# A second written order of the same steps in a two-layer graph kernel

**Profiler page.** The page is one execution under the profiler, slowest core; times in us unless marked ns, Lnnn a source line. Parts: engine busy times, 40 slices in busy tenths (PEclk is TensorE's granted clock), DMA queues, the critical chain, the costliest instruction groups (busy, mean ns, idle before and its releaser), DMA issues. The chain is left out here.

```text
span 1443.8 us, 29108 instructions
## 1 busy us (share of the span) xinstructions
PE 1136.1 (79%) x11217; PEld 830.0 (57%) x11217; DVE 1085.2 (75%) x1964; ACT 698.4 (48%) x1387; POOL 845.1 (59%) x1120
## 2 busy tenths in 40 slices
PE   5968897898969889889878878678888886676653
PEld 4857675675747566657555556555666564454320
DVE  3232496998867878989877887779788989898870
ACT  1323565655553636645465535645357545455321
POOL 0475557644776486775675668745678357720154
PEclk9966898999987989799988988889889997598755
DMA  4645535462523653444424434253334423112000
GB/s 137 225 142 169 189 105 182 136 199 74 180 90 99 182 185 94 155 133 134 137 79 134 137 105 142 80 185 101 138 97 127 157 63 108 43 57 67 0 16 15
DMA packets 124660, 173.22 MB, mean 120 GB/s; under 512 B 62272, under 2 KB 63056, under 8 KB 124496
## 3 DMA queue, kind: packets, MB, share of 16 engines
q1 hardware_dynamic: 105728, 123.16, 28.6%
q0 software_dynamic: 17408, 47.24, 8.8%
q10 hardware_dynamic: 1360, 0.74, 0.2%
HBM read 119.64 MB, written 51.46 MB: 119 GB/s over the span
## 5 line engine op out<-in xcount | busy, mean ns | idle before, releaser
L585 PE MATMUL psL<-H0A,AT 128*128 128x65 f32 x2048 | 289.8, 305 | 18.2 <-issue 9.3
L585 PEld LDWEIGHTS psL<-H0A,AT 128*128 128x128 f32 x2048 | 278.6, 220 | 31.9 <-issue 29.8
L596 PE MATMUL psT<-UM,NEIT 128*128 128x512 f16 (+3 forms) x1024 | 186.7, 326 | 39.3 <-POOL NEIT L1491 25.1
L1324 DVE TENSOR_TENSOR HUB<-HUB 128x1472 f32<-128x1472 f32 (+6 forms) x224 | 185.8, 829 | 27.4 <-ACT HUB L1005 24.7
L673 PE MATMUL psG<-OHB,HL 128*64 128x256 f16 (+1 forms) x2560 | 173.9, 297 | 38.8 <-DVE OHB L1242 24.5
L1629 POOL DMA_INDIRECT rows<-VR,IDX x128 | 162.6, 1270 | 71.2 <-issue 33.5
L682 PE MATMUL psG<-OHB,HL 128*64 128x384 f16 (+5 forms) x2048 | 183.0, 325 | 16.4 <-DVE OHB L1253 13.7
L1325 DVE TENSOR_TENSOR HUB<-HUB 128x1472 f32<-128x1472 f32 (+6 forms) x224 | 186.4, 832 | 0.0
L673 PEld LDWEIGHTS psG<-OHB,HL 128*64 128x64 f16 x2560 | 145.8, 123 | 64.1 <-DVE OHB L1242 29.7
L1671 POOL DMA_INDIRECT out<-FR x128 | 149.2, 1166 | 39.4 <-issue 36.4
L596 PEld LDWEIGHTS psT<-UM,NEIT 128*128 128x128 f16 x1024 | 95.0, 107 | 127.0 <-issue 36.5
(11 more groups left out here) (151 smaller groups left out, 1831.7 us busy)
## 6 DMA issues: line engine op xcount, KB each, us to landing
AT<-in_adjt SPq DMA_DIRECT2D x128, 512.0 KB
RR<-rows SPq DMA_DIRECT2D x128, 288.0 KB
HB<-rows SPq DMA_DIRECT2D x16, 328.0 KB
FR<-rows SPq DMA_DIRECT2D x16, 272.0 KB, 3.9
X<-in_x SPq DMA_DIRECT2D x16, 256.0 KB, 3.9
h<-VR SPq DMA_DIRECT2D x16, 256.0 KB
rows<-VR,IDX POOLq DMA_INDIRECT x128
out<-FR POOLq DMA_INDIRECT x128
```

The lines of the kernel that those rows point to most:

```text
L585: m = e.matmul(ps["L"][:, 65 * t:65 * t + 65], AT[:, n % RING, kk, t * P:t * P + P], H0A[:, T * b + 2 * kp + kk, :], start=(kp == kk == t ...
L596: m = e.matmul(o[:, kk * P:COLS], half(t // 4)[:, at:at + P], UM[:, 0:COLS - kk * P], start=(kk == 0), stop=(kk == 3), skip_group_check=True)
L1324: e.tensor_tensor(b0, a0, a1, ALU.max)
```

**Timings so far.**

| | before |
|---|---|
| median of 3 runs | 1434.89 us (1431.55 to 1438.48) |
| the profiled execution: time, span | 1445.59 us, 1443.8 us |
| mean granted TensorE clock | 0.844 |
| TensorE matmul busy | 1136.1 us (79%) |
| VectorE busy | 1085.2 us (75%) |
| GpSimd busy | 845.1 us (59%) |
| ScalarE busy | 698.4 us (48%) |
| HBM traffic over the span | 119 GB/s |

**Reference program.**

```python
h = jnp.maximum(_layernorm(x), 0.0)
deg = jnp.clip(jnp.sum(adj, axis=2, keepdims=True), 1.0, None)
x = x + jnp.matmul(adj / deg, h)
h = jnp.maximum(_layernorm(x), 0.0)
# layer 1
neigh = (adj_ > 0) & ~eye
rank = jnp.cumsum(ni, axis=-1) - ni
rem = neigh & (sk > 1) & (rank % sk == sk - 1) & mask[:, :, None]
rem = rem | jnp.swapaxes(rem, 1, 2)
nd = jnp.where(rem, 0.0, adj_) > 0
s = jnp.sort(jnp.where(nd[..., None], h[:, None, :, :], jnp.inf), axis=2)
for tau, w in zip((0.25, 0.5, 0.75), (0.25, 0.5, 0.25)):
    pos = tau * jnp.maximum(nv - 1, 0)
    ...
    agg = agg + w * (v_lo + frac * (v_hi - v_lo))
x = x + (jax.nn.relu((h + agg) @ W1 + b1) @ W2 + b2) * mask[..., None]
```

**Modification.** The 2880 letters of `ORDER` are put into another sequence. Each letter occurs as often as before, and the steps behind each letter keep their order among themselves. No other line changes. Nearly all of the string differs; its beginning, one line of the middle and its end are shown, and in the last two lines of each the last merge steps (t), hub coefficient steps (p), weighing steps (Q) and output steps (E, O) can be seen.

```diff
--- before.py
+++ after.py
 ORDER = (
-    "XnMnnUAMMMDWDDUDDAMAMAWRDDADMAUAMDADDUDDRANUUMANDDWNADDgUUUUDUAMMMkDSSSSDSSDMMUSDSDRAUMUWAUhADAMRDDl"
...
-    "NpJdteQTAUWdtaDNdDtDQdemtdmcDmDDDmNDJgQbnmQWdetefAFFdmDLtLDVUeUmFDJntDQtQcdnAMtQttidkmmSKcQtdSSKtQAS"
...
-    "EBcecKFdcrKmddeEcFemOeKmdddFcdKKmFFOmetcKFmdmcEtvdKvtFoQmmQtmdtppKtQVFFQQtQEdQmeLtQtQLdQtQKmteVQteEQ"
-    "JtEtOEEEJGtpGJQtEppLQtEJLLtJtLQQQLttLLLtttQtttttQQaQQOQQQpppEEEEEEELEEOfEEOfLLLL"
+    "nnMMMMXnWAAUDDDMUDMUDAADWDAMDUMRAAARDDDDUDADDADDDNAMMWgNUNUUUUMkMSUDDUUUUUAhMSSSSMSSDSDDDRADMMWDADDD"
...
+    "LmDtQmFdRKDWtQJeFdNiDDmtQaQdDNmAUdQAHetLDeQcdtmONDmteXQgdQtLnfmDDLFUQDdtnQpUQcmepMUnKbdpQkLpMQFdmFLK"
...
+    "dQcFmFFdQdeQdmcmEKmeEmeKKdKFEEemFdFddcdmdEcetVVKemcKFmFccFmmdKttvvoKLtmpFKtQQtQEtOFQdptEdFmetQQtppGd"
+    "QmQtdeEmtptKmepQLtGpQpEJJtLQQJEQQtEJaQttJQtQtQttttQtLttttQfQQQOQQQEEEEEEEEEEOELO"
 )
```

More of the change, by code:

```diff
@@ L39 @@
-    "LdmLAQtednQmadQcndnUTkmeUSSFdSQtMcbSSFFdUQVKLtLtcQtpiQQMSMMKQUVRSQmBSAdcQFmQHDEedcAFKcdMAUADFUmmderT"
-    "dKAKmMEtWmeDddDMDKBcLdmEieDEmDDFFAFKemLDDDDFDdmKEtcADtddcFmvrDDRvUMFeELEogdmmeEdDDthmmcFEKAlNLMFtkpt"
-    "NEEpLcFMNMtFQGUUcWQAQSSDheUDLtlSDSLLMASSSQtSpDFQKFRQQUccMUHALJQtFQtUDdFFMdMMtQttmLApGmJQtDmdQcFOORtX"
-    "NpJdteQTAUWdtaDNdDtDQdemtdmcDmDDDmNDJgQbnmQWdetefAFFdmDLtLDVUeUmFDJntDQtQcdnAMtQttidkmmSKcQtdSSKtQAS"
-    "ApQMFFLpLMUcBUpfdSMQcQUSFQdmmHQEeSSdeRAAmEdtmcdFrdWLmAFdDbeDMmUEmDcEAKLLTUKKKDDmFceeLFdDEMcFiEEmDMtd"
@@ L44 @@
[L44 to L53, removed]
@@ L54 @@
-    "MFEFFrRmmEeedDLDEFLENccKtNLgmNEkSdLSvtSvoEFmSpFdKmmSpdebKpEKKtQQetQdQdtiemmQtpQpJGLFtQQtKSpJtQQQJQtc"
-    "cFtFQQtcFQStJcthtFtlFGptpFtFFJdtddQmctmmQetcQdmdcmtQtttdtetFmmQtdFecQmddeFmHQdmmFQQSdQeFcmdFTmdmKadQ"
-    "EBcecKFdcrKmddeEcFemOeKmdddFcdKKmFFOmetcKFmdmcEtvdKvtFoQmmQtmdtppKtQVFFQQtQEdQmeLtQtQLdQtQKmteVQteEQ"
-    "JtEtOEEEJGtpGJQtEppLQtEJLLtJtLQQQLttLLLtttQtttttQQaQQOQQQpppEEEEEEELEEOfEEOfLLLL"
+    "nnMMMMXnWAAUDDDMUDMUDAADWDAMDUMRAAARDDDDUDADDADDDNAMMWgNUNUUUUMkMSUDDUUUUUAhMSSSSMSSDSDDDRADMMWDADDD"
@@ new lines @@
+    "DDAAlRNDUHDTUAbDDNiDgNBkUMXnnUMHSbSAMSfhSMSUSSSDUrWcDAMUDDnlTBUMrAiLfMFUDWRAADMULAADUAVDRDDLDADDcNFD"
+    "FLLLUDDDDgccNFFcFMkMdFFFMNmLMASUScWhmdeAmdASdFFeLSmlFSRecmddddUUdADDmUeSMmmADDDedbASmWdKSmLdLUMURcMM"
+    "DXUDcKDDDKmDDNKHmeDAdDVmNdDNDADdFDLtAngcmFdenFLLmmLeUdnTkUFFFdmcSSSUMMifcdWmdLebMdFLAUKFmcFSSBcmDSSe"
+    "SDMcdUAARmFtMdtrdcmeGDvDtHLDGAfFtFDAMvmiTDDWtDcdtDBAtrMFRmomtDMeMDKtMtApDpDDdWgUtUDQDFcpQtKUKhFKDmct"
+    "MlQUFFFcQaLNQMtAQLNANAQkSLFSeFFcQtSQDDQcmDUQdmSdmSKtdLQemASdtSLcMURJeQJFdJFDLmdJtSpAFdtdTDhLltmMUdmJ"
@@ new lines @@
+    "ctWmdDQUDDMHtiMQtAeRLttectDLQDmcUAQNtVUAVUdpQNtDDDFDDNQnpgDDpXDQQnQnmQWpmQdQMkdbFSedLAQUKEUmFMSmecSS"
+    "UMmmbSEdEKeMDDmKcAFFSddKFASeBSmDREmctAKLUerDLEDMFdddmTeDLEcHBULcFdKWmFMMAmEiFDLEKFUDtcAedKFrmDtMDtLE"
+    "DUvvdtdoDDEDRmtmDFUAdmtLEcpdtDhtOWDcmFQlMFLMQptDpFgLFFeUAtLMccNptUAOKkSSGQMtLQSQtQNUUFtFFLhcSRAMNQLt"
+    "fcMDQUQeDAdtmAfMKUDtAJSFSDQQJlSStFMdQtcDHFAmdmJUDetRDQDUmdXJdQmNLWQDddtLUQeNmmDTJDNtLDQDtdQemADLciDD"
+    "DdQtDnAptQGAnbgtdndceptFmktUpamcpQVMSSSQdFQQKedMVSUFSmUBQQrmMmdSSAEeUcdWMKmmMSEmRMdKEeAKbEAmmdeddUFd"
@@ new lines @@
+    "DKLDDeDDDHEmtAFFmMdeWDcDDMcAtdTEFtDDFiLcFDAADDtemmDDFdmEUFdtUFDdcEtmBRGtrDcmgMLEdtvAvLtMoAthMmGElWMc"
+    "UUcLFpENtFNteLFkSNcApFSSSKSSSpFQUKLcFDLtDeDLMKQRcQtJMAFDFtKQAtQMJDQtQJFhtdSDMQJOUtLdUcltpTDdmDUQmQAt"
+    "LmDtQmFdRKDWtQJeFdNiDDmtQaQdDNmAUdQAHetLDeQcdtmONDmteXQgdQtLnfmDDLFUQDdtnQpUQcmepMUnKbdpQkLpMQFdmFLK"
+    "cKAMQSbmUdQFSAQdEcWHeKmdMmemmKDELFFedVAmDcEDSdSSBSSmdcfDLSdFEreemUdtRmFcMLdFEcAFdtmcDTDicKMBrDmvFFAL"
+    "tMAWDdKEdtKULEEevtMFELRDtoEDEtKDDFDQUccLDLUtmFFAGmDQQLdtLcFDFQcUFteMmUAtDdtFGFVFOQcmhMKpDQdtOgMAelQc"
@@ new lines @@
+    "dAtNmMQLpdJtkQmNmSWhdmQFfSSSNSFAScQReUtfMJQdSJtdecLDUUUStbmQtltJQMMFMmAtDAdtmDARDDeDLdDdmtmXNJQtdptN"
+    "DWedemtFNdtQmDQDtFnTQDQticpamDDnADApDHdKDLDpWDnpAMpgcdUMFQMQQQQKBKUUmcQkUSQmdEeFSMSeFmSLeASSFdmLUESR"
+    "tUKDSmddMUAmLKcUcdMbADDDDDdDEmUrAEDmWKdAEDMcFFdEEKTAHLUMeVFEKeKmicmFDEcBtvtFRtdFtDDDvdtmVMdGDrtLEELM"
+    "MoFDtLemDcDdUDmmUtAgeQhlcFMpQNtWFNtcAkSFtFLcFQpQQeFNDFUFSApJSLLJQStRLDDSAJLUpmdAdcKphUtmJQSDMUQSSttQ"
+    "dMMttHQQttlDAcMDQAtdOWemtLUtRtUFtLUbDmpDmQdXQDNLetJLDDdAAedmNUDDLmQNTddQFcDfOtmenDFdmWtmQDAgeQtnDGdD"
@@ new lines @@
+    "QBdnQQifmmdcpQdMQUQpLkQFSmaQSFLbmcFMcdEeADDSKSSdmeKDmEUEcLHmFSddEeSrFSVddKDUmFmtdccDMATFELEEetemREKK"
+    "cmLMVdDDUFdictBFMMDFmcdUmWtEUFAGtAAFvmvLMMtrURDtMdEDDFeLtoLdtKLhDUmmEcDetpAMDcFFMDDKGQOttcLFDFDlFpQc"
+    "tApKtcLpAtgeAQFFtFNOKMpQNtddJWUtcLFLQkmmQdcQdtmQSQFNctQFDASQmJdeKQepatDJDdmJtQQJSdLctLUmSdmSSQettASt"
+    "QDdtmmpcQQftdmdfSDURQetFFAmHpTLFdQQQUMdemQhQcDFimDQlQMEVddKBebDEmKLLdWAmdEMmdeMVmLeDRDDDDdFLLDcmDNdm"
+    "FDteDEdgDmEeNKEFtFmcFkSScNSdSctcbSHEGmvtKSSSrKEvKoLLTLEtLLEdmLEtdptipKLGLtFftFeFQtLpQKQKLdmaeQdQtFct"
@@ L58 @@
+    "tLmQttceFhttFmBrpttcQFOFFQcJQKtQtctlFttcptFFptJdedmQmOJQddtQQemmtQJQFFFmmddmJQtQcdddmemQceddQcppQQQm"
+    "dQcFmFFdQdeQdmcmEKmeEmeKKdKFEEemFdFddcdmdEcetVVKemcKFmFccFmmdKttvvoKLtmpFKtQQtQEtOFQdptEdFmetQQtppGd"
+    "QmQtdeEmtptKmepQLtGpQpEJJtLQQJEQQtEJaQttJQtQtQttttQtLttttQfQQQOQQQEEEEEEEEEEOELO"
 )
```

**Outcome.** The edit saved 1.2% of the run time.

| | before | after |
|---|---|---|
| median of 3 runs | 1434.89 us (1431.55 to 1438.48) | 1417.78 us (1415.25 to 1418.6) |
| ratio, 95% interval | | 0.9876, 0.9833 to 0.9919 |
| profiled execution's span | 1443.8 us | 1413.4 us |
| granted TensorE clock | 0.844 | 0.857 |
| TensorE / VectorE busy | 1136.1 / 1085.2 us | 1117.8 / 1083.5 us |

The kernel is 17.1 us faster. So a difference of a few us between the two traces proves nothing by itself. Where it matters, a second trace of nearly the old order is put beside them: a kernel with the old string in all but its last 80 letters, where three letters are moved (profiled at 1439.73 us, span 1437.9 us).

What follows compares the result with a forecast made beforehand. The prediction took no single engine as the bound in the middle, only waits between engines. It took 2.65 us for coefficient steps plus 5 us for the rest, about 8 us, off 1434.89: 1427 us, 8 times in 10 between 1411 and 1442.

Steps and rivals of the forecast that it cites:

- That no busy time is removed, only idle time: Whole kernel: the same steps in another sequence keep the sum of busy time; only idle time between waiting steps can change.
- That order decides most towards the end, where the slack is largest: Towards the end: TensorE busy 104.06 of 140 us from 1160 to 1300, 35.70 of 84 from 1360; little other work to fill.
- The term for the last three coefficient steps, 2.65 us: Behind the last merge step: ScalarE's copies and the small products leave the ending chain, hidden behind merging, saving 2.65 us.
- The two nameless stops: ScalarE's unexplained losses, 4.02 us before the last coefficient steps and 4.90 us at 1382.02, may just move; counted as nothing.
- The term for all the rest, 5 us: Elsewhere: an estimated 5 us, a twentieth of TensorE's 17 us of idle time in each of six middle stretches.
- The rival, a worse order in front costing 2 us in each group: Before the tail: 2 us more idle in each of eight groups against 3 us won, 1448 us; slower by over 0.5%: 0.15.

**Why the prediction was right on the direction and short on the size.**

Measured: 1434.89 to 1417.78 us, ratio 0.9876 (0.9833 to 0.9919). Forecast: 1427 us, between 1411 and 1442, faster with a chance of 0.49.

**The main cause.** In the new order the engines wait less for each other in the middle of the kernel, so the same work is done earlier and the last graph's rows reach memory sooner. Their last scatter started at 1194.5 us, instead of 1221.9 and 1217.5 in two traces of the old order (the second differs from it in the last 80 letters only), while the stretch behind it stayed 218.9 us against 221.9 and 220.4. By 1040 us TensorE had done 8577 matmul records instead of 8324 and 8415; nearly all of this lead came from 680 to 1040 us (3156 records instead of 2925 and 2937). There TensorE's wait for one-hot tiles fell from 14.5 to 2.3 us, and VectorE's merge steps' wait for ScalarE's copies from 12.6 to 2.7 us. A first lead, 1126 records instead of 1017 from 120 to 240 us, doesn't show in the count at 680 us (5423 against 5401 and 5478). By runs, the first 680 of 2880 letters in the new order alone gave 10.7 us (ratio 0.993, 0.9896 to 0.9964), and the other 2200 alone 13.7 us (0.9881, 0.9839 to 0.9922). That is 24 us by parts and 17.1 together, a difference that the intervals don't set clear of noise. That it is these waits which carry the gain is read from the traces; no run removes one of them alone.

**That no busy time is removed, only idle time.** Right. VectorE was busy 1085.2 us before and 1083.5 after. TensorE's fell from 1136.1 to 1117.8 us with the same 11217 matmuls, about what a mean granted clock of 0.857 instead of 0.844 gives (1136.1 x 0.844 / 0.857 = 1118.9).

**That order decides most towards the end, where the slack is largest.** Wrong. The letters from 2470 on in the new order alone gave nothing (1434.28 us against 1431.28, ratio 1.0006, 0.997 to 1.0042), and of the difference between the two traces only 3 us stand behind the last scatter.

**The term for the last three coefficient steps, 2.65 us.** Wrong. Those three steps moved ahead, and nothing else, gave 1435.95 us against 1434.48 (ratio 1.002, 0.9994 to 1.0047). The steps stood on the chain of waits, so I took their length for gain (and left out the third copy by ScalarE, which starts at 1402.17 us and is part of them). But VectorE's weighing, 3.9 us, runs beside them and ends almost at the same time. From the last merge to the adding up it is 4.56 us with the steps behind the last merge and 4.32 us with them ahead, so the term was worth 0.24 us. It looked larger because of a stop of 4.02 us at this place in the one execution that was profiled (7.57 us there).

**The two nameless stops, counted as nothing.** Right in the decision. Neither of them stands on the chain of waits of any of the thirteen other traces, and six of these have the old end. The one behind the last merge made that one execution some 3 us longer (7.57 against 4.56 us) and is no part of the change's effect.

**The term for all the rest, 5 us.** Far too small, and the step that made the forecast 9 us short. It was an estimate: a twentieth of TensorE's 17 us of idle time, taken in each of six stretches like the one from 520 to 680 us. Neither the twentieth nor the six came from a row, and the stretch that it was scaled from was the densest of before; there the new order did even less (1355 records against 1457). The stretch from 680 to 1040 us had 75 us of TensorE's idle time in 360, and the new order took 22.9 us of these. With 0.24 us for the coefficient steps, the rest would have had to be about 17 us to meet the measured time. That the forecast had the right direction is in part luck: of its two terms one was worth next to nothing, and the other was a guess.

**The rival, a worse order in front costing 2 us in each group.** It didn't happen to the whole, but a loss by order is real: 400 letters of the same new order (2220 to 2620) put alone into the old one cost 15.8 us (ratio 1.0125, 1.0076 to 1.0175).

**What the clock did.** With the first 220 letters new the granted clock from 120 to 180 us was 0.91 instead of 0.74, and the kernel took 1436.4 us against 1433.92 (ratio 1.0026, 0.9991 to 1.0061). So the faster clock at the start isn't the cause of the gain there: by 240 us this kernel had done 1539 matmuls, and the kernel before 1537. With letters 220 to 680 new instead, the clock was 0.78 in that stretch, 1637 matmuls were done by 240 us and 7.5 us were gained (ratio 0.996, 0.993 to 0.9989). At the very end, in the order that is new but for letters 680 to 1525 (1410.4 us), 40 products put into TensorE's idle time raised the clock from 0.50 to 1.00 and 0.98 for 10 us and shortened the first products of the network from 2.08 to 1.13 us. The Trainium skill ("TensorE: Matmul & The Clock Gate", What's actually happening) gives two states for this clock gate, 1.2 and 2.4 GHz. The trace agrees here, with 0.50 in the 5 us before those products and 1.00 in 5 us in which they ran.

**What stays open.** Letters 1525 to 2470 alone showed no gain (ratio 0.9989, 0.9956 to 1.0021), and those from 2470 alone showed none either (1.0006, 0.997 to 1.0042), but with both in place 10 us are gained on top of the new beginning (1410.4 us for the order that is new but for letters 680 to 1525, against 1420.6, from two series; ratios 0.986 and 0.993). With the first alone, TensorE was ahead at 1040 us (3089 records from 680 us on, before 2925) and gave it back by 1280 us (1847 against 2021), as if the old end had no use for the lead. Which steps of the end use it isn't settled. It isn't letters 2220 to 2620, since with these old again the kernel of 1410.4 us kept its time (1410.27 us, ratio 0.9849, 0.9817 to 0.988). Nor is it settled how the new beginning's lead travels. With the first 680 letters new alone, TensorE had done 8484 matmuls by 1040 us, little more than the old order's 8324 and 8415, but 10579 by 1280 us against 10341 and 10373, and the last scatter started at 1199.5 us.

**What to carry to other kernels.**

The worth of a change of order doesn't add up from its pieces. Three stretches that showed no gain one at a time gave 13.7 us together, and 400 letters that cost 15.8 us alone made no difference inside the order that is new but for letters 680 to 1525. So keep or drop such changes by measuring the whole. A milestone near the end (here the last graph's scatter, 23 to 27 us earlier) tells more than how far an engine is ahead in the middle, but only together with the time behind it: in the one kernel that lost, the scatter came 8 to 12 us earlier than in the old order too, and the time behind it was 238.9 us instead of some 220. A step on the chain of waits is worth only the margin to the next path beside it (0.24 us here, not 2.65), and a stop that stands in one profiled execution has to be looked for in a second before it is put into a sum. The Trainium skill ("Perfetto Trace Analysis", Optimization Strategy) says that performance may be improved by interleaving stretches in which different engines are the most contended. This case agrees, by 17.1 us from another interleaving of the same steps. Idle time alone doesn't tell where such a gain lies: the stretch from 680 to 1040 us held it, with TensorE idle for 21% of it, but the one from 1040 to 1280 us, idle for 20%, did not.

**What the hardware showed that I hadn't expected.**

The runs of one program spread widely: the kernel before went from 1423.81 to 1440.26 us in 31 runs of one series, and the one with the old order in the first 680 letters and the new one behind from 1406.69 to 1429.75 in 10. A single run of before can so be off by 8 us, half of the change's effect. The order that is new but for letters 680 to 1525 went only from 1408.39 to 1411.18, but 4 runs are too few to say that its order is the reason. What makes the spread wasn't tested. The kernel's last 23 us are GpSimd issuing the last 16 output stores (L1671) one by one, 0.96 us each and 0.30 us between, in the kernel before (23.4 us) and after (23.3 us) alike.
